# A two-layer mixture-of-experts kernel: threshold search in float32 with ScalarE's help, the last partial sum added batch by batch, values as the loaded side in the local attention, and spare products around it

**Profile.** One profiled execution on the slowest core, in us unless ns is written; L12 is line 12 of the kernel. 1 busy time (PEld: TensorE's weight loads), 2 busy tenths in 40 slices (PEclk: granted clock), 3 DMA queues, 4 the chain that ended last, 5 costly groups with the idle time before them and its releaser, 6 DMA issues.

```text
span 456.1 us, 6707 instructions
## 1 busy us (share of the span) xinstructions
PE 307.6 (67%) x2113; PEld 239.2 (52%) x2113; DVE 284.1 (62%) x1113; ACT 142.5 (31%) x285; POOL 219.1 (48%) x325
## 2 busy tenths in 40 slices
PE   3877850026999988802788888888500037999976
PEld 1676720014668756501577777778400025887753
DVE  2589777787335333638468999984488775553234
ACT  2657500020343351200355555553110001244302
POOL 3264445006767787852534554431330008677760
PEclk9989955557899997955699999996555558999999
DMA  4466699520113545669930000300100000111137
GB/s 147 124 227 227 231 302 323 174 99 24 46 47 111 147 131 159 181 176 283 366 132 1 25 24 24 116 25 24 46 0 1 1 1 29 32 38 43 42 100 219
DMA packets 42136, 50.75 MB, mean 111 GB/s; under 512 B 3907, under 2 KB 26006, under 8 KB 42102
## 3 DMA queue, kind: packets, MB, share of 16 engines
q1 hardware_dynamic: 38518, 43.61, 30.1%
q0 software_dynamic: 3584, 6.73, 4.8%
HBM read 29.89 MB, written 20.43 MB: 110 GB/s over the span
## 4 chain that ended last, share of the span: by engine, by line
POOL 29%; DVE 28%; issue 20%; PE 14%; DMA 4%; ACT 2%; SPq 1%; POOLq 0%; DVEq 0%; ACTq 0%
POOL arena L619 12%; POOL y_rows L635 9%; DVE junk L1406 6%; POOL y_rank L635 5%; PE psum L871 4%; DVE row_max L1592 3%; DVE z L1244 2%; PE psum L1146 2%; POOL rstd L477 2%; DVE prob L1601 2%; DMA mod_b<-mod_rows 2%; PE psum L979 1%; DVE fails L1414 1%; POOL h L579 1%; PE psum L1116 1%
## 5 line engine op out<-in xcount | busy, mean ns | idle before, releaser
L619 POOL DMA_INDIRECT arena<-h_rows,row_idx x56 | 61.0, 1089 | 83.2 <-DVE row_idx L1483 68.0
L1041 PE MATMUL psum<-w,arena 128*128 128x128 f32 (+1 forms) x448 | 56.7, 285 | 2.5 <-ACT arena L762 2.5
L762 ACT ACTIVATE arena<-psum,vec_cols 128x512 f32<-128x512 f32 (+1 forms) x64 | 38.1, 603 | 63.1 <-PE psum L1024 62.4
L1041 PEld LDWEIGHTS psum<-w,arena 128*128 128x128 f32 (+1 forms) x448 | 53.1, 190 | 5.5 <-issue 4.2
L1024 PE MATMUL psum<-xgT,w 128*128 128x512 f32 (+1 forms) x128 | 50.7, 542 | 1.3 <-ACT xgT L756 0.8
L477 POOL TENSOR_TENSOR rstd<-var_eps,minus_half 128x2 f32<-128x2 f32 x32 | 22.6, 706 | 58.1 <-DVE var_eps L1236 58.1
L635 POOL DMA_INDIRECT y_rows<-o_e,row_idx x32 | 40.4, 1263 | 9.8 <-issue 9.8
L979 PE MATMUL psum<-count,same 128*128 128x3 bf16 x30 | 5.6, 187 | 48.9 <-DVE junk L1406 48.9
L1024 PEld LDWEIGHTS psum<-xgT,w 128*128 128x128 f32 x128 | 24.6, 202 | 19.2 <-issue 16.3
L1146 PE MATMUL psum<-v_grp,arena 128*128 128x36 f32 x256 | 31.6, 282 | 0.3 <-ACT arena L824 0.3
L1146 PEld LDWEIGHTS psum<-v_grp,arena 128*128 128x128 f32 x256 | 31.5, 201 | 0.5 <-issue 0.5
(11 more groups left out here) (240 smaller groups left out, 697.2 us busy)
## 6 DMA issues: line engine op xcount, KB each, us to landing
y_rows<-zeros SPq DMA_DIRECT2D x8, 1024.0 KB, 4.7
mod_b<-mod_rows SPq DMA_DIRECT2D x2, 1536.0 KB, 10.8
h_rows<-h SPq DMA_DIRECT2D x24, 128.0 KB, 1.9
w<-in_L_ffn_W SPq DMA_DIRECT2D x1, 2048.0 KB, 11.1
w<-in_L_ffn_W SPq DMA_DIRECT2D x2, 1024.0 KB, 6.5
y_rank<-zeros SPq DMA_DIRECT2D x2, 1024.0 KB, 9.3
h_rows<-zeros SPq DMA_DIRECT2D x2, 1024.0 KB, 10.8
x<-in_L_attn_x SPq DMA_DIRECT2D x4, 256.0 KB, 3.5
```

Source lines behind the costliest of these rows:

```text
L619: g.indirect_dma_start(out=xg[0:m, e % LOOK, j, :], out_offset=None, in_=h_dram[l], in_offset=bass.IndirectOffsetOnAxis(ap=row_idx[0:m, e, ...
L762: g.activation(hid[:, (e + 1) % 2, c, 0:w], hid_bank[(FC * u + c) % 3][:, 0:w], fn, bias=vec_cols[:, k:k + 1]).then_inc(s_hid_ready, 1)
L1041: ins = g.matmul(o, hid[:, e % 2, c, j * P:j * P + m], w2[l][:, e, c, :], start=(c == 0), stop=(c == FC - 1))
```

**Old kernel.**

| what | us |
|---|---|
| median time of 3 runs | 458.16 |
| profiled execution: its own time | 457.82 |
| profiled execution: its span in the profile | 456.1 |
| busy: TensorE / VectorE / GpSimd / ScalarE | 307.6 / 284.1 / 219.1 / 142.5 |
| a search round, first count to first count (15 in each layer) | 1.84 |
| ScalarE, exponential of 128x128 with a running sum: the pass, the read of the sum | 0.402, 0.186 |
| a steady stage of the local attention, row maximum to row maximum | 11.59 |

**Reference program.**

```python
def _L0_ffn_ref(x, Wg, W1, b1, W2, b2):          # k = 512 of n = 2048 tokens for each of 8 experts
    S = jax.nn.sigmoid(xt @ Wg).T
    G, I = jax.lax.top_k(S, k)
    ex = xt[I]
    hid = gelu(einsum('ekh,ehf->ekf', ex, W1) + b1[:, None, :])
    out = (einsum('ekf,efh->ekh', hid, W2) + b2[:, None, :]) * G[..., None]
    return zeros_like(xt).at[I.reshape(-1)].add(out.reshape(-1, h)).reshape(b, l, h)

def _L1_attn_ref(x, W_qkv, b_qkv, W_out, b_out):  # blocks of L = 64, H = 16 heads of HD = 8
    q, k, v = split(x @ W_qkv.T + b_qkv, 3, axis=-1)
    qb, kb, vb = (to_blocks(q * HD ** -0.5), to_blocks(k), to_blocks(v))
    attn = softmax(einsum('bhnld,bhnmd->bhnlm', qb, kb), axis=-1)
    out = einsum('bhnlm,bhnmd->bhnld', attn, vb)
    return from_blocks(out) @ W_out.T + b_out

def _L1_ffn_ref(...):                             # top 2 experts per token, at most cap = 308 tokens per expert
    gates, ids = top_k(softmax(x @ Wr + br), 2)   # an expert keeps its highest gates
    ...

for layer in (0, 1):
    h = layernorm(x) * (1 + ca) + sa
    x = x + ga * attention(h)
    h = layernorm(x) * (1 + cb) + sb
    x = x + gb * experts(h)
```

**Change tried.** Six things are done.

1. The search splits each value's bits into a high part (8 rounds) and a low part (7 rounds), both as float32 whole numbers. VectorE counts two candidates; ScalarE counts the third with a Sign pass and a running sum; the matmul waits for both. The step to an int32 "clear" flag is gone and the next candidates come from one multiply-add. Splitting, one turn between the parts and a join at the end are added.
2. Between the layers the seventh tensor is no longer added whole. It is added batch by batch in `x_experts`, one operation more for each batch on VectorE (2) and GpSimd (6). `x_most` waits until GpSimd has issued all scatters. The second layer's first-half W1 is loaded after one fewer sum, and its W2 in the middle of the local attention.
3. In the local attention's products the values (a 128x32 tile) are the loaded side and the probabilities (128x64) the moving side: 16 products for a unit in place of 8, into four column groups of one bank.
4. Their result is transposed, so ScalarE copies it (128x256) and TensorE turns it back with two 128x128 transposes; the division is then one operation on 128 partitions in place of two on 64.
5. Even units' products stand right behind the odd transposes, and in their old place the back transposes.
6. Spare products (results unused) stand ahead of the local attention, 10 in place of 8 and later, and in its last stages.

```diff
-VW = 2 * HD + 2
+VW = 32
+VG = P // VW
+LOW = 14
+TURN = (30 - LOW) // 2
...
                     if l == 1 and b == 4:
                         sp.wait_ge(s_x_mid, FIRST)
                         sp.wait_ge(s_xe_ready, B - FIRST)
                         sp.dma_start(w1[1][:, 4:8, :], ...).then_inc(s_w1b_in, 16)
+                        sp.dma_start(w2[1][:], ...).then_inc(s_w2_in[1], 16)
...
-                    sp.wait_ge(s_part_ready, E - 2)
+                    sp.wait_ge(s_part_ready, E - 3)
...
             def x_experts(b):       # GpSimd; VectorE's has the same two lines
+                pool.wait_ge(s_part_in[E - 2], 16)
                 pool.wait_ge(s_y_in[b], 16)
                 pool.wait_ge(s_x_most, 1)
+                link(g.tensor_tensor(batch_tiles(y_last, b), batch_tiles(y_last, b), batch_tiles(part[E - 2], b), ALU.add))
                 link(g.tensor_tensor(batch_tiles(y_last, b), batch_tiles(y_last, b), gb, ALU.mult))
...
+            g.memset(sent[:], 0.0).then_inc(s_scat_sent, 1)      # GpSimd, behind the first layer's scatters
...
+            def signs(l):           # ScalarE
+                for r in range(ROUNDS):
+                    act.wait_ge(s_cand_ready, ROUNDS * l + r + 1)
+                    g.activation(junk[:, TRY - 1, :], highT[:] if r < TURN else restT[:], ACT.Sign, scale=1.0,
+                                 bias=cand[:, TRY - 1:TRY], accum_out=count[:, TRY - 1:TRY]).then_inc(s_sign_ready, 1)
...
+            def lraw_(u):           # ScalarE
+                act.wait_ge(s_lpv_done, u + 1)
+                if u >= 2:
+                    act.wait_ge(s_lb_done, u - 1)
+                g.copy(o_raw[:, u % 2, :], bank[6][:, 0:2 * P]).then_inc(s_lr_ready, 1)
...
                     pe.wait_ge(s_count_ready, ROUNDS * l + r + 1)
+                    pe.wait_ge(s_sign_ready, ROUNDS * l + r + 1)
                     g.matmul(bank[2][:, 0:TRY], same[:], count[:], start=True, stop=True).then_inc(s_total_done, 1)
...
-            keep_warm(8, bank[0])
+            pe.wait_ge(s_scat_sent, 1)
+            keep_warm(10, bank[0])
...
             def lpv(u):
-                for j in range(HP):
-                    ins = g.matmul(bank[6][:, j * 2 * VW:(j + 1) * 2 * VW], probT[:, u % 2, j * P:(j + 1) * P],
-                                   v_grp[:, b % 2, 2 * t:2 * t + 2, j, :], start=True, stop=True)
+                for h in range(2):
+                    for j in range(HP):
+                        r, c = VW * (j % VG), P * (j // VG) + BL * h
+                        ins = g.matmul(bank[6][r:r + VW, c:c + BL], v_grp[:, b % 2, 2 * t + h, j, :],
+                                       probT[:, u % 2, j * P + BL * h:j * P + BL * h + BL], start=True, stop=True)
+            def lback(u):
+                pe.wait_ge(s_lr_ready, u + 1)
+                transposes(bank[6][:, 2 * P:4 * P], [o_raw[:, u % 2, k * P:(k + 1) * P] for k in range(2)]
+                           ).then_inc(s_lb_done, 1)
...
+                if st - 1 >= B:
+                    keep_warm(3 if st - 1 == B else 2, bank[1])
+                if 0 <= st - 3 < B:
+                    lback(TB * (st - 3) + 1)
...
                     lt(TB * (st - 2) + 1)
+                    lpv(TB * (st - 2))
...
                     proj(TB * (st - 3) + 1)
+                if st - 1 >= B:
+                    keep_warm(2, bank[1])
                 if 0 <= st - 2 < B:
-                    lpv(TB * (st - 2))
+                    lback(TB * (st - 2))
...
             def x_most():
+                dve.wait_ge(s_scat_sent, 1)
...
                 for r in range(ROUNDS):
-                    for k in range(TRY):
-                        ins = g.tensor_scalar(junk[:, k, :], valT[:], cand[:, k:k + 1].bitcast(F32), None, ALU.is_ge, ALU.add,
+                    dve.wait_ge(s_cand_ready, ROUNDS * l + r + 1)
+                    at = highT if r < TURN else restT
+                    for k in range(TRY - 1):
+                        ins = g.tensor_scalar(junk[:, k, :], at[:], cand[:, k:k + 1], None, ALU.is_ge, ALU.add,
                                               accum_out=count[:, k:k + 1])
                     ins.then_inc(s_count_ready, 1)
...
-                    link(g.tensor_copy(clear[:], clear_f[:]))
-                    link(g.tensor_tensor(cand[:], cand_x[:], clear[:].to_broadcast([P, TRY]), ALU.bitwise_xor))
+                        g.scalar_tensor_tensor(out=cand[:], in0=move[:, r, :], scalar=passes[:], in1=next_c[:],
+                                               op0=ALU.mult, op1=ALU.add).then_inc(s_cand_ready, 1)
...
             def lnorm_(u):
-                dve.wait_ge(s_lpv_done, u + 1)
+                dve.wait_ge(s_lb_done, u + 1)
...
-                for h in range(2):
-                    r = slice(BL * h, BL * h + BL)
-                    ins = g.tensor_tensor(o_blk[r, u % 2, :].rearrange("p (j k d) -> p j k d", k=2, d=HD),
...
+                g.tensor_tensor(o_blk[:, u % 2, :].rearrange("p (j k d) -> p j k d", k=2, d=HD),
+                                ps[:, :, 0:2 * HD].rearrange("p j (k d) -> p j k d", d=HD),
+                                inv.unsqueeze(3).to_broadcast([P, HP, 2, HD]), ALU.mult).then_inc(s_ln_ready, 1)
```

More of the change, by code:

```diff
@@ L45 @@
 FIRST = 2
+IDENT_SET, ZERO_SET, CAUSAL_SET, STEP_SET, MASKS_SET, CONST_SET = range(1, 7)
 def adaln_moe_kernel(nc, a, out):
@@ L145, in adaln_moe_kernel @@
         v_grp = sb("v_grp", [P, 2, NB, HP, VW])
+        o_raw = sb("o_raw", [P, 2, 2 * P])
         o_blk = sb("o_blk", [P, 2, D])
@@ L162, in adaln_moe_kernel @@
         junk = sb("junk", [P, TRY, P], BF16)
[L163 to L169, removed]
+        cand = sb("cand", [P, TRY])
+        next_c = sb("next_c", [P, TRY])
+        unit = sb("unit", [P, ROUNDS])
+        side = sb("side", [P, 2, TRY])
+        move = sb("move", [P, ROUNDS, TRY])
+        first = sb("first", [P, ROUNDS, TRY])
+        limit = sb("limit", [P, 2, TRY])
+        part_f = sb("part_f", [P, 2])
+        part_i = sb("part_i", [P, 2], I32)
+        bits = prob[:, 0, 0:P].bitcast(I32)
+        highT, lowT, restT = [prob[:, 0, k * P:(k + 1) * P] for k in range(1, 4)]
+        passed = sb("passed", [P, TRY])
+        passes = sb("passes", [P, 1])
+        floor_c = sb("floor_c", [P, 1])
+        high_c = sb("high_c", [P, 1])
+        high_i = sb("high_i", [P, 1], I32)
+        low_i = sb("low_i", [P, 1], I32)
+        thr_i = sb("thr_i", [P, 1], I32)
         count = sb("count", [P, TRY], BF16)
@@ L193, in adaln_moe_kernel @@
         o_e = sb("o_e", [P, 2, 4, D])
+        sent = sb("sent", [P, 1])
         y = sb("y", [P, NT, D])
@@ L224, in adaln_moe_kernel @@
         s_scat = [sem(f"s_scat{e}") for e in range(E)]
+        s_scat_sent = sem("s_scat_sent")
         s_x_most = sem("s_x_most")
@@ L227, in adaln_moe_kernel @@
         s_x_out = sem("s_x_out")
[L229 to L233, removed]
+        s_set = sem("s_set")
         s_vecT_done = sem("s_vecT_done")
@@ L283, in adaln_moe_kernel @@
         s_lpv_done = sem("s_lpv_done")
+        s_lr_ready = sem("s_lr_ready")
+        s_lb_done = sem("s_lb_done")
         s_ln_ready = sem("s_ln_ready")
@@ L296, in adaln_moe_kernel @@
         s_val_ready = sem("s_val_ready")
-        s_step_set = sem("s_step_set")
         s_gate_ready = sem("s_gate_ready")
         s_valT_done = sem("s_valT_done")
+        s_cand_ready = sem("s_cand_ready")
+        s_sign_ready = sem("s_sign_ready")
         s_count_ready = sem("s_count_ready")
@@ L407, in _ @@
                         sp.dma_start(w1[1][:, 4:8, :], a["L1_ffn_W1"][4:8].rearrange("e d f -> d e f")).then_inc(s_w1b_in, 16)
+                        sp.dma_start(w2[1][:], a["L1_ffn_W2"].rearrange("e (c p) d -> p e c d", p=P)
+                                     ).then_inc(s_w2_in[1], 16)
                     sp.wait_ge(s_h2_ready, B * l + b + 1)
@@ L532, in later_constants @@
                 link(g.tensor_tensor(sub_mask[:], sub_mask[:], head_mask[:, 2 * HJ:3 * HJ], ALU.add))
-                g.tensor_tensor(sub_mask[:], sub_mask[:], head_mask[:, 3 * HJ:4 * HJ], ALU.add).then_inc(s_const_set, 1)
+                g.tensor_tensor(sub_mask[:], sub_mask[:], head_mask[:, 3 * HJ:4 * HJ], ALU.add).then_inc(s_set, 1)
             def steps():
                 for r in range(ROUNDS):
-                    for k in range(TRY):
-                        g.memset(step_f[:, r, k:k + 1], float((TRY - k) * 4 ** (ROUNDS - 1 - r)))
-                g.memset(step_f[:, ROUNDS, :], 0.0).then_inc(s_step_set, 1)
+                    g.memset(unit[:, r:r + 1], float(4 ** (TURN - 1 - r) * 2 ** LOW if r < TURN else 4 ** (ROUNDS - 1 - r)))
+                for k, (a_, b_, c_) in enumerate(((1.0, -0.75, 1.0), (1.0, -0.5, 2.0), (-1.0, 0.25, -3.0))):
+                    g.memset(side[:, 0, k:k + 1], a_)
+                    g.memset(side[:, 1, k:k + 1], b_)
+                    g.memset(limit[:, :, k], 0.0)
+                    for r, half in ((0, 2.0 ** (LOW - 1)), (TURN, 0.5)):
```

(86 more changed lines are left out.)

29 lines of the change are left out of this document (10 added, 19 removed).

**Forecast.** Each part was taken to act on a stretch where one chain sets the end, VectorE in steady local attention stages. Gains of 8 + 4 + 3 + 2.5 + 1.5 = 19 us gave 439 us, range 429 to 450.

**After the run.** The edit saved 3.1% of the run time.

The changed kernel took 443.99 us (median of 4 runs, 442.67 to 446.96) beside 458.54 us (457.72 to 459.56): ratio 0.9691, 95% interval 0.9631 to 0.975, or 11.5 to 16.9 us less. The profiled execution took 446.96 us, the longest of the four, with a span of 444.8 us beside 456.1 us. Ratios leave out slow runs, those over 1.5% above the fastest of the same kernel; that is one run in what follows, of the changed kernel with the old search (454.42 us).

A forecast was written before the change was run, and what follows sets the result against it.

The forecast's parts named there:

- the terms: Whole kernel: search 8, hand-over 4, steady local attention 3, attention's end 2.5, first stages 1.5 us; sum 19 us.
- The way to slower that it feared: Local attention: 32 non-overlapping passes add 1.87 us a unit, TensorE limits, 3.7 us in 8 stages; about 472 us; slower 0.05.
- 8 us for it: Both searches: 0.35 us a round, 10.5 us over 30 rounds, less about 2.5 us for splitting, turning and joining.
- ScalarE's count to last a little longer than VectorE's two: Search round: ScalarE's count, by its exponential's 0.40 + 0.19 us, outlasts two VectorE counts, so 0.35 us a round is gained.
- The hand-over term: Between the layers: without the 2.29 us addition ahead, x_most starts near 201.3 us; first batch gains about 4 us.
- The steady stages of the local attention: Local attention: division falls from 0.59 to about 0.3 us, twice a stage; 0.5 us over six or seven stages, 3 us.
- VectorE works almost without a gap, so it sets the 11.59 us: Steady local attention stage: nearly gapless VectorE sets its 11.59 us length, so a shorter division saves 0.5 us a stage.
- That the products themselves would be shorter: Local attention: products into four column groups should be shorter than the 1.87 us of a unit.
- The end of the attention: Attention's end: products took 3.47 us at half clock; spare products and shorter tiles give back 2.5 us after added hops.
- the forecast's mechanism: Attention's end: spare products and shorter tiles win back time from products at half clock, 2.5 us after the added hops.
- The first stages: First local attention stages: spare products and shorter tiles give 1.5 us.
- The step from the spare products to a full clock in the first stages: First local attention stages: spare products, with shorter tiles, were to bring 1.5 us.

**Why the prediction was right, and which terms were off.**

The prediction was 439 us (429 to 450); 444.0 us was measured, so the direction and range were right and the gain was 14.5 us where the terms add up to 19. The way to slower that it feared, 32 product passes that don't overlap and cost 1.87 us more for each unit, did not come: a unit's products took 0.65 us in place of 1.87.

**The main cause is the search.** The kernel before with the new search alone took 450.75 us beside 458.31, 8.1 us less by its ratio (6.6 to 9.6), over half of the change's 14.2 us (by its ratio of 0.9691). Taken out of the changed kernel it cost less, about 4.6 us by the two ratios (0.9791 and 0.9691), with an uncertainty of some 4 us, where the old products cost 3.9 us and the whole addition 3.2 us in the same way. So the search is the largest part either way, but that it is over half is shown by the first run alone. The prediction said 8 us for it, from 0.35 us in each of 30 rounds less 2.5 us for splitting, turning and joining. A round fell by 0.39 us (1.835 to 1.445), which is 11.7 us over 30. The prediction took ScalarE's count to last a little longer than VectorE's two; its sum was read 0.13 us before VectorE's second. In the changed kernel the two searches got 7.5 us shorter, so the splitting, the turn and the join cost 4.2 us, of which about 0.75 us is a conversion that a fill on GpSimd held up (last section). That 8 and 7.5 lie so close is in part luck: the rounds' gain was put 1.2 us too low, and what is taken off it 1.7 us too low.

**The hand-over term was right**: 4 us forecast, 4.1 measured (11.39 to 7.30 us from the last scatter to the second layer's first reciprocal root). With the whole addition put back, that stretch was 11.40 us again. The reason given held: the 2.29 us addition of the seventh tensor and the wait for its transfer (it began 2.4 us behind the last scatter) stood directly ahead of the two whole-tensor operations, which now begin 0.2 us behind it. The additional per-batch operations cost nothing visible in the steady stages.

**The steady stages of the local attention: 3 us forecast, 2.05 measured.** The step that failed is "VectorE works almost without a gap, so it sets the 11.59 us". That was nearly true of the kernel before (its one wait in a stage was 0.40 us), but a gain on the busiest engine counts only until the next wait. VectorE's division got 0.3 us shorter twice a stage; at the same time the change put an even unit's products in front of the odd unit's projection on TensorE, and VectorE's wait for that projection grew from 0.40 to 1.05 us. So the three settled stages gained 0.21 us each instead of 0.5; the rest of the 2.05 us came in the first two and the last of the six. With only the projection moved ahead of the products and of the gate logits in front of it, the wait was gone, a steady stage fell from 11.54 to about 10.4 us, and the kernel took 440.29 us. This went further than undoing the change's order, as 0.40 us of the wait were there before. That the products themselves would be shorter was right: 1.87 to 0.65 us for a unit, 2.9 times faster.
**The end of the attention: 2.5 us forecast, 1.96 measured.** Without the spare products that stretch took 28.71 us instead of 26.69, as before the change (28.65), with the granted clock at 0.50 to 0.52 from 300 us on; with the old products and the spare ones it took 27.86. So the spare products alone gave 0.79 us there, the new products alone nothing, and both together 1.96: the forecast's mechanism, products at full clock and shorter, holds, and the size was 0.5 us too large. In the whole time the spare products' share was too small to be measured (ratio 0.9701 without, 0.9691 with).

**The first stages: 1.5 us forecast, nothing measured.** The forecast ties this to the spare products and the shorter ones. The step from the spare products to a full clock in the first stages failed at the second: the clock was at full speed in the first stage, which ended 1.06 us sooner, and then fell to half for the second, which took 1.06 us longer.

**What the prediction left out.** The stretches by themselves give 15.6 us (3.5 + 4.0 + 4.1 + 2.05 + 1.96). Nothing was put down for what the first layer's experts do with a search that ends earlier. In the profiled executions their stretch took 100.1 us in the kernel before and 101.5 to 104.0 us in the six kernels with the new search. From the search's first operation to the last scatter the kernel before took 135.0 us and those six 132.2 to 134.6: on average 1.4 us less, where the search itself was 3.5 to 4.25 us shorter. About half of what is given back is in GpSimd's 32 scatters, whose issues took 40.5 us in the kernel before and 41.0 to 42.5 us in the six, longest where they meet VectorE's whole additions (below). The times speak for a smaller loss: the kernel with the new search alone gained 6.6 to 9.6 us, and its profiled execution was its longest. So how much is lost on average, and why the new timing makes these meetings longer, stays open. The second layer's experts took 71.4 us in the kernel before and 70.3 to 73.2 us in the six, which shows no such order.

**What to carry to other kernels.**

In a chain of short steps that repeats 30 times, 0.4 us a step came to the largest part of this change. But look at the stretch behind it too: in the profiles part of the first search's gain was given back there. In a pipelined stage the busiest engine's saved time can turn into a wait when an in-order engine next to it is asked for something later than before: after the edit, look at what ends that engine's idle time, and put ahead whatever it waits for; here that took the kernel from 444.0 to 440.3 us. Full clock in the stage behind spare products says nothing of the next: here it was 1.0 in the first and 0.5 at the start of the second, so look at the granted clock one stage further on.

**What the runs showed of the hardware.**

- **A conversion waited out a fill on another engine.** The conversion of 128x128 int32 to float32 on VectorE took 1.30 us (73.27 to 74.57) in the changed kernel, where GpSimd filled the wider value tile from 72.69 to 74.49:

```profile
72.69 1.80 POOL L537 MEMSET v_grp<- 128x2048 f32 x1
```

  With the new search alone, where that tile is narrower, it took 0.54 us, and it too ended just behind the fill (72.87 us):

```profile
71.82 1.05 POOL L535 MEMSET v_grp<- 128x1152 f32 x1
...
72.41 0.54 DVE L1461 CAST prob<-prob 128x128 f32<-128x128 int32 x1
```

  In the second layer's search, with no fill beside it, it took 0.22 us:

```profile
335.95 0.22 DVE L1497 CAST prob<-prob 128x128 f32<-128x128 int32 x1
```

  The Trainium skill's "SBUF — State Buffer", section "Who interferes with whom", says that VectorE and GpSimd share a pair of ports, held for a whole instruction, and that a cast can be one of those that need it; the rows agree. The wide fill rather than the narrow one is 0.76 us of the first layer's search, 25.05 us instead of 24.31; with the old products put back, where the tile is narrow too, the search also took 24.31 us.

- **A scatter's issue stretched under a whole addition.** A scatter's issue on GpSimd takes about 0.97 us; the one that met VectorE's 2.29 us addition of two whole tensors took 3.01 us:

```profile
157.81 0.98 POOL L672 DMA_INDIRECT y_rows<-o_e,row_idx  x1 [0.30 <-issue]
...
158.98 2.29 DVE L1424 TENSOR_TENSOR y<-y,w 128x2048 f32<-128x2048 f32 x1 [3.70 <-DMA w<-y_rows]
159.10 3.01 POOL L672 DMA_INDIRECT y_rows<-o_e,row_idx  x1 [0.30 <-issue]
```

  It ended 0.84 us after the addition. Such meetings happen five times in the first layer's experts, with 1.89 to 3.06 us for the issue over the eight kernels.
